# The order of VectorE's work in causal attention: rotations and maxima ahead of masks, one copy from ScalarE to VectorE, norms and transposes in other units

## The diff under test

The last part of the turned outputs is transposed in unit 4 (was 3) and the first norm product issued in unit 8 (was 9). VectorE copies the first turned tiles out in unit 7, which ScalarE did. On VectorE, rotation parts 2 and 3 of the second half come ahead of the masks of units 0 and 1 (were behind those of 1 and 2), and the other rotation parts and both maxima are spread anew.

```diff
@@ -564,11 +564,11 @@
                 scores(U)
             if U >= 2:
                 weighted(U - 2)
-            if u == 3 and h:
+            if u == 4 and h:
                 transpose_o(h - 1, 3, 8, 6)
             elif u == 7:
                 transpose_o(h, 0, 3, 4)
-            elif u in (9, 10) and h + 1 < HEADS:
+            elif u in (8, 10) and h + 1 < HEADS:
                 norms_q(2 * h + 2 + (u == 10))
             if u in QBLOCKS and U < NU:
                 c, first, last, ahead = QBLOCKS[u]
@@ -782,9 +782,6 @@
             s.activation(PT[U % 4].ap().rearrange("p (j q) -> p j q", j=2)[:, :, c0:512],
                          bank(2 * (U % 2), 2).rearrange("p (j q) -> p j q", j=2)[:, :, c0:512],
                          AF.Exp, bias=nbq.ap()[:, n:n + 1]).then_inc(exp_done, 1)
-            if u == 7:
-                s.wait_ge(ot_mm, 2 * h + 1)
-                s.copy(oT.ap()[:, h * 1024:h * 1024 + 384], bankb(4)[:, 0:384]).then_inc(ot1_done, 1)
             if u == 11 and h + 1 < HEADS:
                 bound_q(h + 1)
 
@@ -997,10 +994,14 @@
                             bass.AP(rz, i, [[8, 128], [1, n], [0, 128]]),
                             ALU.mult).then_inc(o_done, 1)
 
-        def keep_o(h):
-            v.wait_ge(ot_mm, 2 * h + 2)
-            v.tensor_copy(oT.ap()[:, h * 1024 + 384:(h + 1) * 1024],
-                          bankb(6)[:, 0:640]).then_inc(ot2_done, 1)
+        def keep_o(h, part):
+            v.wait_ge(ot_mm, 2 * h + part + 1)
+            if part == 0:
+                v.tensor_copy(oT.ap()[:, h * 1024:h * 1024 + 384],
+                              bankb(4)[:, 0:384]).then_inc(ot1_done, 1)
+            else:
+                v.tensor_copy(oT.ap()[:, h * 1024 + 384:(h + 1) * 1024],
+                              bankb(6)[:, 0:640]).then_inc(ot2_done, 1)
 
         for U in range(NU):
             h, u = U // NH, U % NH
@@ -1008,30 +1009,38 @@
             a, b = 2 * h + 2, 2 * h + 3
             if u == 0 and h:
                 evict_o(h - 1, 1)
+                part_q(2, 2 * h + 1)
+            elif u == 1 and h:
+                part_q(3, 2 * h + 1)
             elif u == 5:
                 evict_o(h, 0)
-            elif u in (9, 10) and ahead:
-                max_q(a + (u == 10))
+            elif u == 7:
+                keep_o(h, 0)
+            elif u == 8 and ahead:
+                part_q(3, a)
+                max_q(a)
+            elif u == 9 and ahead:
+                part_q(0, b)
+            elif u == 10 and ahead:
+                max_q(b)
+            elif u == 11 and ahead:
+                part_q(1, b)
             mask_unit(U)
             if u == 1 and h:
                 evict_o(h - 1, 2)
-                part_q(2, 2 * h + 1)
-            elif u == 2 and h:
-                part_q(3, 2 * h + 1)
-            elif u == 3 and h:
-                keep_o(h - 1)
-            elif u == 4 and ahead:
+            elif u == 3 and ahead:
                 part_q(0, a)
-            elif u in (6, 7, 8) and ahead:
-                part_q(u - 5, a)
-            elif u == 9 and ahead:
-                part_q(0, b)
+            elif u == 4 and h:
+                keep_o(h - 1, 1)
+            elif u == 5 and ahead:
+                part_q(1, a)
+            elif u == 6 and ahead:
+                part_q(2, a)
             elif u == 11 and ahead:
                 bias_q(h + 1)
-                part_q(1, b)
         evict_o(HEADS - 1, 1)
         evict_o(HEADS - 1, 2)
-        keep_o(HEADS - 1)
+        keep_o(HEADS - 1, 1)
 
         def weight_piece(q, i):
```

## The computation

```python
q = rope(einsum('bim,ghmd->bghid', xn, w_aq));  k = rope(einsum('bim,gmd->bgid', xn, w_ak))
v = einsum('bim,gmd->bgid', xn, w_av)
s = einsum('bghid,bgjd->bghij', q * d**-0.25, k * d**-0.25) - 1e30 * (i < j)
p = softmax(s, axis=-1)
x = x + einsum('bghid,ghdm->bim', einsum('bghij,bgjd->bghid', p, v), w_ao)
x = x + down(silu(gate(xn2)) * up(xn2))       # xn2: x normalised again
```

## Baseline

| what | us |
| --- | --- |
| median of 3 runs (1440.6 to 1441.55) | 1441.33 |
| the profiled execution: its own time | 1440.24 |
| its span, slowest core (cores 1435.3 to 1438.7) | 1438.7 |
| TensorE busy (94% of the span) | 1351.7 |
| VectorE busy (59%) | 844.5 |
| ScalarE busy (41%) | 595.3 |

### Its profile

The page is one execution under the profiler, slowest core; times in us unless marked ns, Lnnn a source line. Parts: engine busy times, 40 slices in busy tenths (PEclk is TensorE's granted clock), DMA queues, the critical chain, the costliest instruction groups (busy, mean ns, idle before and its releaser), DMA issues.

```text
span 1438.7 us, 22194 instructions; the slowest of 8 cores (1435.3 to 1438.7 us)
## 1 busy us (share of the span) xinstructions
PE 1351.7 (94%) x7360; PEld 665.5 (46%) x7504; DVE 844.5 (59%) x1485; ACT 595.3 (41%) x710; POOL 126.2 (9%) x208
## 2 busy tenths in 40 slices
PE   3699999989898999899999999999999999999998
PEld 2344455555555444344444444444444444444443
DVE  4675556666665445687787878787878413131313
ACT  4667156666666233555545554555555000000000
POOL 0000011111111000000000000000001000000000
PEclk9899999999999999899999999999999999999999
DMA  9921133333303654555555555555555748576762
GB/s 262 260 99 47 27 59 60 60 59 60 60 16 60 168 154 121 114 88 89 88 88 89 88 88 89 88 89 88 89 88 83 167 74 170 101 166 105 146 119 72
DMA packets 40142, 145.27 MB, mean 101 GB/s; under 512 B 4960, under 2 KB 5088, under 8 KB 35808
## 3 DMA queue, kind: packets, MB, share of 16 engines
q0 software_dynamic: 24768, 90.19, 37.3%
q1 hardware_dynamic: 15264, 53.66, 12.8%
HBM read 217.23 MB, written 16.78 MB: 163 GB/s over the span
## 4 chain that ended last, share of the span: by engine, by line
PE 86%; ACT 5%; DVE 4%; issue 4%; DMA 0%; ACTq 0%; DVEq 0%
PE ps L644 37%; PE ps L684 21%; PE ps L596 8%; PE ps L481 7%; PE ps L462 4%; PE ps L446 3%; ACT a_PT L782 3%; PE ps L513 3%; PE ps L542 3%; DVE s_bn L863 1%; DVE a_qT L900 1%; ACT a_qraw L759 1%; PE ps L425 1%; PE ps L611 1%; DMA a_xst<-x_kv 0%
## 5 line engine op out<-in xcount | busy, mean ns | idle before, releaser
L644 PE MATMUL ps<-c_x2T,d_ws 128*128 128x512 bf16 x1380 | 317.7, 381 | 3.4 <-ACT c_x2T L810 1.9
L684 PE MATMUL ps<-e_wd,d_gu 128*128 128x512 bf16 x1380 | 302.6, 379 | 1.5
L644 PE MATMUL ps<-d_xs,d_ws 128*128 128x512 bf16 x1034 | 241.4, 380 | 1.2
L796 ACT ACTIVATE d_ws<-d_ws,s_zpv 128x2048 bf16<-128x2048 bf16 x88 | 171.2, 1992 | 122.0 <-DMA d_ws<-w_gu 121.9
L644 PEld LDWEIGHTS ps<-c_x2T,d_ws 128*128 128x128 bf16 x1408 | 137.8, 98 | 168.9 <-issue 3.5
L684 PEld LDWEIGHTS ps<-e_wd,d_gu 128*128 128x128 bf16 x1408 | 137.6, 98 | 166.3
L782 ACT ACTIVATE a_PT<-ps,s_nbq 128x1024 bf16<-128x1024 f32 (+1 forms) x192 | 165.8, 904 | 76.7 <-PE ps L513 68.7
L644 PEld LDWEIGHTS ps<-d_xs,d_ws 128*128 128x128 bf16 x1056 | 103.5, 98 | 125.7 <-issue 1.8
L1045 DVE TENSOR_TENSOR d_ws<-d_ws 128x1024 bf16<-128x1024 bf16 x220 | 137.9, 683 | 18.6 <-ACT d_ws L796 18.5
L1089 DVE TENSOR_SCALAR e_wd<-e_wd 128x2048 bf16<-128x2048 bf16 x44 | 30.2, 693 | 199.4 <-DMA e_wd<-w_d 194.6
L481 PE MATMUL ps<-a_xlT,a_wq 128*128 128x512 bf16 x496 | 131.5, 379 | 7.8 <-ACT a_PT L782 6.5
(11 more groups left out here) (84 smaller groups left out, 1140.9 us busy)
## 6 DMA issues: line engine op xcount, KB each, us to landing
d_ws<-w_gu POOLq DMA_DIRECT2D x88, 512.0 KB, 8.5
e_wd<-w_d POOLq DMA_DIRECT2D x44, 512.0 KB, 6.3
a_xst<-x_kv SPq DMA_DIRECT2D x16, 1024.0 KB, 12.1
a_wq<-w_q POOLq DMA_DIRECT2D x16, 512.0 KB, 5.1
a_wo<-w_o POOLq DMA_DIRECT2D x16, 512.0 KB, 7.9
c_xo<-x_kv SPq DMA_DIRECT2D x8, 1024.0 KB, 9.2
r_buf<-c_rt SPq DMA_DIRECT2D x8, 1024.0 KB, 6.0
e_rsl<-r_buf SPq DMA_DIRECT2D x32, 256.0 KB, 9.3
```

The lines of the kernel that those rows point to most:

```text
L644: mm = e.matmul(bank(m_bank(q, k)), wset[q % 3].ap()[:, w0 + c * 128:w0 + (c + 1) * 128], moving[k](c), start=(c == 0), stop=(c == 7))
L684: return e.matmul(bank(DBANK[t]), guT[hc].ap()[:, t * 128:(t + 1) * 128], wd[i % 5].ap()[:, hh * 512:(hh + 1) * 512], start=(hc == 0), sto ...
L796: s.activation(half, half, AF.Identity, bias=zpv.ap()).then_inc(wz_done, 1)
```

## A guess before measuring

TensorE was taken to set the pace in attention, so only its waits could be won: 22.8 us won less 6 given back makes 17, so 1441.3 - 17 = 1424 us, range 1418 to 1434.

## Measured

Faster: a run takes 2.2% less time than it did.

The changed kernel takes 1409.14 us, median of 4 runs (1408.82 to 1409.79), against 1441.2 us before: ratio 0.978, 95% interval 0.976 to 0.980. That is 32.1 us less, where 17 had been forecast.

What follows compares the result with a forecast made beforehand.

Steps and rivals of the forecast that it cites:

- TensorE sets the pace, and only its waits can be won: In attention, a head of about 18 us has TensorE busy 16.1 us, VectorE 11.7, ScalarE 11.8; only TensorE's waits count.
- The two waits are in every head and both go: Unit 4's scores wait for rotated queries, the second norm product for the first's maximum; over 15 heads both waits go.
- the forecast counted 15 waits of each by inference: Recorded were 14 score waits and 8 norm waits; seven unrecorded norm products were matched to seven waits of the query product.
- TensorE come to these scores at 352.8: At unit 4's scores, TensorE, free at 353.25 and rid of 0.44 us of transposes, would come at 352.8; rotation ends about 351.7.
- A wait is worth its recorded idle time, 0.81 and 0.71 us, together 22.8 us: Score waits of 0.81 us and norm waits of 0.71 us each, over 15 heads, make 12.1 + 10.7 = 22.8 us.
- No other wait was in the sum: The forecast gain counted only the waits of unit 4's scores and of the second norm product, 22.8 us.
- 0.4 us a head, 6 us, are given back: Loss taken off the gain for a later mask 1 and for TensorE meeting exponentials sooner: 0.4 us a head, 6 us.
- Half of it, 0.2, was for mask 1: Mask 1, behind two rotation parts, ends near 351.94 while its reader stood at 351.83: about 0.2 us given back.
- The other half: TensorE, ahead by 1.5 us a head, will meet exponentials sooner; included in the 0.4 us a head given back.
- The strongest way to the other side: VectorE's strict order delays masks 0, 1 and 8; weighted products wait over 1.8 us a head: some 1446 us; slower 0.04.

## Looking back

### Why the prediction was wrong in size

The main cause of the gain of 32.1 us is that VectorE's order no longer keeps TensorE waiting in the heads: 2.15 us of TensorE's time a head were won, in 15 heads. Before, TensorE lost 2.17 us in a head at four places, and after, 0.09. Two waits make up 1.81 of it. The scores of unit 4 stood 0.95 us for rotated queries that were queued behind mask 2; the second norm product stood 0.86 us for a maximum that was queued behind mask 8 and a rotation. With the rotation alone put back the kernel took 1426.8 us (17.7 more than the changed one), with the first norms and their maximum alone put back 1421.5 (12.4 more), with the copy alone back on ScalarE 1415.4 (6.3 more), with the transposes alone back in unit 3 1413.0 (3.9 more). The other 0.36 us were two short waits in unit 10, for exponential 8 and mask 8, which came late because ScalarE copied a turned tile ahead of them; with the norms and their maximum put back and this copy left on VectorE, neither wait was there. The four add up to more than 32.1, since each was undone with the rest in place: the rotation's wait is 0.28 us longer with the transposes out of unit 3, 0.23 us of the copy's 0.36 is a wait of the first norm product that exists only in unit 8, and the transposes wait only when the rotation stands ahead of the last division.

The prediction's steps, one by one:

- **TensorE sets the pace, and only its waits can be won.** Right. In the heads read, the time followed the lost TensorE time to 0.01 us (2.08 won, period 2.09 shorter), while VectorE got work added (busy 850.7 us, 844.5 before).
- **The two waits are in every head and both go.** Right. Core 0 of the kernel before has no record of some matmuls, and the forecast counted 15 waits of each by inference. Cores with all records show 15 and 15, and the changed kernel none. In the changed kernel the rotation's last part ends at 303.07 in a head whose unit-4 scores start at 304.57. The forecast also had TensorE come to these scores at 352.8 in a head of core 0, from a recorded end (353.25) less the recorded length of five transposes (0.44). By starts it is 353.08 less 0.28, which is the same by luck, as the two errors cancel.
- **A wait is worth its recorded idle time, 0.81 and 0.71 us, together 22.8 us.** Too little; this is the first mis-sized term. The starts show 0.95 and 0.86 us lost, or 27.2 us. A product of 512 columns, behind which the scores waited, is recorded 0.38 us long though the next may start after 0.215; one of 129 columns, behind which the norm product waited, 0.22 us though the next may start after 0.057 (eight take 0.62). So some 0.16 us of each wait lies under a recorded end. With the rotation put back 1.06 us of idle time stood beside 1.23 us lost, with the norms put back 0.69 beside 0.85. The Trainium skill (Perfetto Trace Analysis, Tensor Engine Instruction) says that the profiler estimates the end of a TensorE instruction and doesn't observe it; the trace agrees, by the same numbers. The Trainium skill (TensorE: Matmul & The Clock Gate, Single matmul latency) puts a lone product of 512 columns at (398 + 512)/2.4 = 379 ns; the trace has 379 as the recorded length. The Trainium skill (TensorE: Matmul & The Clock Gate, Wait — 56ns, not 53.3ns?) has 215.7 ns from start to start of such products; the trace has 215.
- **No other wait was in the sum.** That missed 0.20 and 0.16 us a head (5.4 us) in unit 10, for exponential 8 and mask 8. They are as short as the 0.16 us under the recorded end, or hardly longer, and so TensorE's list of waits has nothing of them. The weight loads had them, as idle times of 0.51 and 0.46 us. They came from the copy of the turned tile, ahead of exponential 8 on ScalarE: without it both were zero, also with the norms and their maximum back in their old places. The forecast noted that this copy left and gave it no price.
- **0.4 us a head, 6 us, are given back.** This is the second mis-sized term: 0.09 us a head, 1.4 us, were. Half of it, 0.2, was for mask 1, said to end 0.1 us after its reader's start. In the changed kernel it ends at 303.27 and its reader starts at 303.60:

```profile
302.39 0.68 DVE L897 TENSOR_TENSOR a_qT<-a_t,a_t 128x512 bf16<-128x512 f32 x1
...
302.99 0.28 DVE L978 TENSOR_TENSOR a_PT<-a_PT,a_mask 128x256 bf16<-128x256 bf16 x1
...
303.60 0.28 PE L542 MATMUL ps<-a_VT,a_PT 128*128 128x129 bf16 x2
```

The estimate had been taken from one head in which VectorE's division came late, 0.26 us behind the start of unit 1's scores; in 12 of the 13 others it comes about 0.1 us ahead of it (258.91 against 259.01). The other half, that TensorE would meet exponentials sooner, was taken from no row, and nothing was lost to it in the heads read. ScalarE still has idle time ahead of its exponentials (44.8 us in the whole changed kernel, 76.7 before).

In sum: 16.8 (forecast) + 4.4 (hidden part of the two waits) + 5.4 (waits not in the list) + 4.6 (not given back) = 31.2 us, against 32.1 measured; the longer heads of before make up most of the rest. The strongest way to the other side was that masks 0, 1 and 8, now behind other work, would delay the weighted products by over 1.8 us a head. In the heads read their readers lost nothing, and 0.09 us was lost at mask 2.

What stays open: what the rotation, norm and copy parts would each give when made alone on the kernel before was not tried. Nor were the remaining rotation parts and the second maximum, which the change also spreads anew, put back alone; none of the four waits in a head of before was for them. With the copy on ScalarE the two longest heads take 0.3 us more, with exponential 7 late; why it is late stays open.

### What to carry to other kernels

Price a TensorE wait by starts and not by the recorded idle time: take the start of the last group, add its count times the spacing in a full row, and compare with the next start. A look at the idle times of the weight loads finds places where the matmul rows may hide a short wait; here two such waits, repeated in 15 heads, were worth 5.4 us. They are only a pointer: in the changed kernel the weight load at 312.71 shows 0.29 us of idle time, and the product behind it starts with nothing lost.

When the pacing engine waits for an engine that is only 65% busy, as VectorE was here (11.65 of 18 us), the order of that engine's list is what to change: work whose reader comes soon goes ahead of work that itself must wait (here a rotation and a maximum ahead of a mask that waits for an exponential). Before subtracting a loss for what such a reordering delays, read the slack in several heads and not in one.

### What the runs showed of the hardware

Spacing and recorded length of TensorE's products differ by 0.16 us at full granted clock (0.215 against 0.379 us for 512 columns, 0.057 against 0.22 for 129), so "busy" can read 100% while time is lost: the changed kernel's core 1 has TensorE busy for 200.00 of 200 us within attention although 0.09 us a head is still lost.

A copy of 128 x 384 bf16 out of PSUM took 0.47 us on ScalarE in the kernel before and 0.36 us on VectorE in the changed one.
